# Meeting rows of a two-sided path search gathered by TensorE instead of VectorE

**Profile.** How to read it: one execution, slowest core, us unless ns; L and a number is a source line. 1 busy time by engine, 2 the same in 40 slices (tenths; PEclk the granted TensorE clock), 3 DMA queues, 4 the chain that set the end, 5 groups by cost and what they waited for, 6 DMA issues and landing times.

```text
span 182.2 us, 3483 instructions
## 1 busy us (share of the span) xinstructions
PE 110.1 (60%) x1109; PEld 76.7 (42%) x1109; DVE 154.0 (85%) x737; ACT 105.2 (58%) x195; POOL 40.4 (22%) x101
## 2 busy tenths in 40 slices
PE   6999970000267500000004878999999999989990
PEld 6799960000146200000001334655666666656670
DVE  4999968999999999999999179998898989894441
ACT  3777685899992000053150079878777786877710
POOL 7955894000000000000000000014051322223150
PEclk9999997555555885555555899999999999999999
DMA  4995018300079600010203421005463729193666
GB/s 158 351 351 186 5 14 351 127 0 0 2 244 338 230 0 0 0 60 14 72 14 116 70 37 24 4 0 61 58 62 53 77 45 104 18 112 34 81 66 168
DMA packets 19602, 16.88 MB, mean 93 GB/s; under 512 B 5760, under 2 KB 19200, under 8 KB 19456
## 3 DMA queue, kind: packets, MB, share of 16 engines
q1 hardware_dynamic: 14336, 12.69, 21.5%
q0 software_dynamic: 3808, 3.67, 17.1%
q10 hardware_dynamic: 1440, 0.30, 0.8%
HBM read 7.48 MB, written 9.18 MB: 91 GB/s over the span
## 4 chain that ended last, share of the span: by engine, by line
DVE 43%; PE 30%; DMA 8%; POOL 6%; ACT 3%; issue 3%; SPq 2%; ACTq 1%; DVEq 0%; POOLq 0%
PE y L1330 12%; PE h L1311 8%; DMA X<-in_x_dram 6%; DVE Y L1089 6%; DVE R L873 6%; PE t L1311 4%; DVE A L841 3%; DVE enter L1076 3%; DVE carry L861 3%; DVE bcarry L1075 3%; DVE M L862 3%; PE e L1270 3%; POOL lengths L461 3%; SPq L317 2%; DVE Y L1086 2%
## 5 line engine op out<-in xcount | busy, mean ns | idle before, releaser
L482 POOL DMA_DIRECT2D out_dram<-E x14 | 17.0, 1217 | 129.8 <-DVE E L1060 129.8
L1330 PE MATMUL y<-w2T,XT 128*128 128x256 bf16 x256 | 37.7, 273 | 0.4 <-DVE XT L1050 0.4
L1330 PEld LDWEIGHTS y<-w2T,XT 128*128 128x128 bf16 x256 | 24.9, 98 | 14.7 <-DVE XT L1050 0.7
L1348 PE MATMUL h<-w1T 128*128 128x512 bf16 x21 | 6.5, 463 | 36.5 <-DVE XT L969 36.5
L653 ACT ACTIVATE h_int<-h,b_s 128x512 int16<-128x512 f32 x37 | 25.3, 686 | 4.9 <-PE h L1311 4.3
L1311 PE MATMUL h<-M,w1T 128*128 128x512 bf16 x74 | 21.9, 380 | 0.5 <-ACT M L646 0.4
L659 ACT ACTIVATE code<-Y,shifts 128x640 bf16<-128x640 bf16 x3 | 2.5, 829 | 31.5 <-DVE enter L1076 31.5
L1050 DVE TENSOR_SCALAR XT<-h_int 128x1024 bf16<-128x1024 int16 x28 | 12.1, 439 | 8.6 <-ACT h_int L653 8.6
L1254 PE MATMUL t<-ident_bf,w_raw 128*128 128x128 bf16 x32 | 4.6, 312 | 24.3 <-ACT w_raw L587 22.7
L1348 PEld LDWEIGHTS h<-w1T 128*128 128x128 bf16 x21 | 2.2, 116 | 40.4 <-DVE XT L969 37.3
L653 ACT ACTIVATE h_int<-t,b_s 128x512 int16<-128x512 f32 x19 | 13.0, 686 | 3.3 <-PE t L1311 3.0
(11 more groups left out here) (231 smaller groups left out, 291.2 us busy)
## 6 DMA issues: line engine op xcount, KB each, us to landing
X<-in_x_dram SPq DMA_DIRECT2D x8, 512.0 KB, 9.1
out_dram<-b_s SPq DMA_DIRECT2D x7, 512.0 KB, 5.6
out_dram<-E POOLq DMA_DIRECT2D x14, 256.0 KB, 4.3
w_raw<-in_L_ffn_w_dram SPq DMA_DIRECT2D x2, 1024.0 KB, 5.9
S<-in_ctx_dram SPq DMA_DIRECT2D x1, 512.0 KB, 4.0
out_dram<-E SPq DMA_DIRECT2D x4, 128.0 KB, 3.0
path_dram<-A SPq DMA_DIRECT2D x3, 160.0 KB, 1.8
path_dram<-XT SPq DMA_DIRECT2D x3, 160.0 KB, 1.9
```

The source lines that it names most:

```text
L482: nc.gpsimd.dma_start(tiles_out[:, b:b + 2, quad_of(g), :], res[:, g % 2, 2 * h:2 * h + 2, :], accum_op=ALU.add).then_inc(out_stored[g % 2 ...
L1330: mm = nc.tensor.matmul(bank67[t // 2][:, t % 2, :], hq[:, g % 2, n, t * P:t * P + P], w2T[:, n, :], start=(n == 0 and not bias), stop=(n ...
```

**Timings so far.**

| | before |
|---|---|
| time, median of 3 | 184.52 us (183.7 to 184.53) |
| span of the profiled execution | 182.2 us |
| busy in it: DVE / PE / ACT / POOL | 154.0 / 110.1 / 105.2 / 40.4 us |
| DVE share of the chain that ended last | 43% |
| forward slots with meeting rows, then the reduction to the start | 59.13 to 69.61 us |
| last backward scan starts | 98.91 us |
| last weight copy of ACT before its idle time (22.06 us) | 54.55 us, 1.27 long, two of them |
| f32 weight load 128x128 (L1213), median | 140 ns |
| token matmuls L1201, L1203 | 56.03 to 61.86 us |
| granted TensorE clock, 54.7 to 59.2 / 59.2 to 63.8 us | 0.50 / 0.87 |

**Computes.**

```python
D = pairwise_euclidean(ctx, layernorm(x))                  # 64 x 512 per batch
R[i, j] = D[i, j] + min(R[i-1, j], R[i, j-1], R[i-1, j-1])
path = backtrack(R)                                        # from (63, 511) to (0, 0)
x = x + zeros.at[j_idx].add(ctx[i_idx])
q = fixed_quant(layernorm(x))
x = x + quantised_linear(relu(fixed_quant(quantised_linear(q, w1, b1))), w2, b2)
```

**Patch.** In slots 32 to 38 VectorE no longer adds up the meeting rows; it does the diagonals of slots 30 to 36 there, which before stood among and behind the steps of the reduction. ScalarE makes seven 128x128 diagonal matrices, the identity times `last_row[:, c]`, ahead of its work on the weights. TensorE multiplies each with its row of `R` as soon as that is scanned, all into one PSUM bank, behind the weight transposes and ahead of the token matmuls. VectorE adds the eighth chunk's row with one instruction that reads the PSUM sum, and that waits for the seventh matmul. Seven diagonals are gone from the tail, three are left in it.

```diff
+        lane_of_row = sb("lane_of_row", [P, CH - 1, P])
+        met_rows = bank01[1][:, 0:W + 1]
+        def scan_count(row):
+            return 5 * row - 6
@@ scalar
+            for c in range(CH - 1):
+                nc.scalar.activation(lane_of_row[:, c, :], ident[:, :], ACT.Copy,
+                                     scale=last_row[:, c:c + 1]).then_inc(lanes_marked, 1)
             act.wait_ge(w_loaded, 64)
@@ vector
-            def meeting_row(c):
-                if c == 0:
-                    return nc.vector.tensor_scalar(meet[:, :], R[:, HR, :], last_row[:, 0:1], None, ALU.mult)
-                return nc.vector.scalar_tensor_tensor(out=meet[:, :], in0=R[:, HR + c, :], scalar=last_row[:, c:c + 1],
-                                                      in1=meet[:, :], op0=ALU.mult, op1=ALU.add)
+            def last_meeting_row():
+                return nc.vector.scalar_tensor_tensor(out=meet[:, :], in0=R[:, SLOTS - 1, :], scalar=last_row[:, CH - 1:CH],
+                                                      in1=met_rows, op0=ALU.mult, op1=ALU.add)
...
-                    if s >= HR:
-                        signal(meeting_row(s - HR))
-                    elif s >= 2:
+                    if s >= 2:
                         signal(diagonal(s - 2))
...
-            link(meeting_row(CH - 1))
+            v.wait_ge(rows_met, 1)
+            link(last_meeting_row())
...
-            signal(diagonal(HR - 2))
+            signal(diagonal(HR + 5))
...
-            signal(diagonal(HR - 1))
+            signal(diagonal(HR + 6))
...
-            signal(diagonal(HR + 0))
+            signal(diagonal(SLOTS - 1))
...
-            signal(diagonal(HR + 1))
-            v.wait_ge(step_done, steps[0] - 4)
+            v.wait_ge(step_done, steps[0] - 3)
             signal(nc.vector.tensor_scalar(NL_more[:, :, :], NL[:, HR - 1:SLOTS, :], 1.0, None, ALU.add))
             v.wait_ge(dve_order, own[0])
             link(nc.vector.transpose(bests_T[:, :, :], bests[:, :, :]))
-            signal(diagonal(HR + 2))
             link(nc.vector.tensor_reduce(least[:, :], bests_T[:, 0, :], mybir.AxisListType.X, ALU.min))
-            signal(diagonal(HR + 3))
             link(nc.vector.scalar_tensor_tensor(out=chosen[:, :], in0=bests_T[:, 0, :], scalar=least[:, :],
                                                 in1=bests_T[:, 1, :], op0=ALU.is_equal, op1=ALU.mult))
-            signal(diagonal(HR + 4))
             link(nc.vector.reduce_max(start[:, :], chosen[:, :], mybir.AxisListType.X))
-            signal(diagonal(HR + 5))
-            signal(diagonal(SLOTS - 1))
-            signal(diagonal(HR + 6))
@@ tensor
+            pe.wait_ge(lanes_marked, CH - 1)
+            for c in range(CH - 1):
+                pe.wait_ge(step_done, scan_count(HR + c))
+                mm = nc.tensor.matmul(met_rows, lane_of_row[:, c, :], R[:, HR + c, :], start=(c == 0), stop=(c == CH - 2))
+            mm.then_inc(rows_met, 1)
             for g in range(2):
                 place_tokens(g)
```

More of the change, by code:

```diff
@@ L252, in align_ffn_kernel @@
         own_marked = sem("own_marked")
+        lanes_marked = sem("lanes_marked")
+        rows_met = sem("rows_met")
         x1_ready = sem("x1_ready")
```

**Estimate beforehand.** The prediction took VectorE's chain of waits through its scans to bound the kernel. Savings of 0.37 + 0.56 + 0.53 = 1.46 us, less 0.15 for the hand-over, gave net 1.3 us: 183.2 us, range 182.5 to 184.2.

**Outcome.** The edit saved 0.74% of the run time.

The changed kernel takes 182.48 us (median of 6, 182.36 to 183.39) against 184.09 us before (median of 6, 183.5 to 184.53): a ratio of 0.9926, 95% interval 0.9904 to 0.9948, so 1.36 us less (0.0074 x 184.09; 0.96 to 1.77). The ratio is taken over all runs and not from the two medians, which lie 1.61 us apart, inside the same interval. Its profiled execution has a span of 180.5 us.

The account below looks back on a forecast made before the run.

Parts of the forecast that it names:

- The slots: Seven forward slots on VectorE with diagonals in place of meeting rows take 5.11 us instead of 5.48: 0.37 us less.
- The reduction: After the last forward scan, seven of ten diagonals go: four between links save 0.56 us, three behind the last 0.53.
- The hand-over: TensorE's seventh product after scan 37 barely fits VectorE's slot of some 0.75 us; stall and PSUM read cost 0.15 us.
- ScalarE's copies: ScalarE's seven copies, some 1.6 us in all, end before 59 us.
- One for one to the end: What VectorE saves in its chain, which runs to 98 us, arrives in full at the kernel's end.
- The other side: Hand-over and PSUM operand cost over 1 us, later token matmuls change TensorE's clock at feed-forward start: 185.2 us; slower: chance 0.04.

**Why the prediction was right.**

The forecast was 183.2 us, 1.3 less than a before of 184.52. The measured gain is 1.36 us (0.96 to 1.77), and its parts came out as forecast. The absolute time fits less well: the measured 182.48 lies 0.7 below the forecast, 0.02 under the lower edge of the range (182.5 to 184.2). Of that, 0.4 is the time before, which came out at 184.09 over more runs; the other 0.3 is that the medians differ by 1.61 us and not by 1.3, which lies within the interval of the gain.

**The main cause.** The kernel's seven meeting rows and seven diagonals change places around a wait. In each of the last forward slots VectorE's scan waits for the minimum of neighbours `M` anyway: with nothing between, it starts 0.26 us behind it; with a diagonal 0.27; with a meeting row 0.34; with both 0.47. The place between them holds one short instruction nearly for free. In the reduction to the start cell, a chain in which each instruction needs the one before, the program waits for an instruction first and issues the diagonal then; so it held up the next one by its full 0.13 to 0.14 us, four times, or stood behind the last one, three for 0.53. Moving the meeting rows to TensorE frees the place, moving the diagonals fills it. From the scan of slot 31 to the start mask, the first instruction of the way back, the kernel before takes 10.94 us; TensorE gathering alone 10.57; the diagonals moved alone 10.82; both 9.57. The two steps alone sum to 0.49 us, together they give 1.37, so most of the gain, 0.88 us, exists only when both are made. The times say the same less sharply: on one chip TensorE gathering alone took 0.28 us off (-0.07 to 0.62), the diagonals moved alone added 0.15 (between 0.24 less and 0.51 more), both took 1.16 off (0.75 to 1.58).

**The slots**, forecast 0.37 us for diagonals instead of meeting rows at 0.73 and 0.78 us a slot: right, 0.41 measured.

**The reduction**, forecast 0.56 us for four diagonals between links and 0.53 for three behind the last: right, 1.06 measured against 1.09. The forecast priced a diagonal at 0.14 us here and took whole slots, 0.73 us with a diagonal, from rows there. So it had both prices right without saying why they differ; that a slot with neither would still take 0.71 us, and that the move therefore has to go with the gathering, is what the runs added.

**The hand-over**, forecast at 0.15 us for a stall and the PSUM operand: right in kind, 0.10 measured. From the end of the scan of slot 37 at 63.40 to VectorE's use of the sum at 64.25 is 0.85 us at the half clock, against a slack of 0.75; the estimate was 0.56 for the product plus two semaphore hops of 0.05 to 0.16 each, 0.66 to 0.88. The sum fits, the pieces only in part: the product took 0.69 (63.45 to 64.14) and the hops 0.05 and 0.11. The 0.56 was scaled from the wrong rows: line 1213 is TensorE's transposes, 64 of them with one record each, while the f32 products (lines 1201 and 1203 before, 1344 in the change) show as two weight loads and two matmuls each. That these overlap kept the product near the estimate, which was luck. Without the products and the wait the kernel is not faster by anything that the timing resolves (182.58 against 182.66 us), and the 0.10 is seen in the trace alone. The PSUM operand costs nothing that shows: 0.28 us for the instruction, as from SBUF.

**ScalarE's copies**, forecast at 1.6 us and off the path: 2.14 us, and off the path, since they put off only the weight copies, which ended at 57.88 us, 1.3 ahead of the first product.

**One for one to the end**, forecast because VectorE's chain runs on to the last backward slot: the start mask came 1.34 us earlier, the last backward scan 1.31, the time fell by 1.36. The profiled span fell by 1.7 (182.2 to 180.5), and the 0.4 beyond lies behind the backward slots; a second profiled execution of the changed kernel lacks it. From the last backward scan to the end it is 83.3 us before and 82.9 and 83.3 in the two of the change, so that 0.4 is the spread from one execution to the next.

**The other side**, that the hand-over and a changed TensorE clock cost the gain: the clock did stay at 1.2 GHz longer (0.50 granted in 59.2 to 63.8 us, before 0.87), but of TensorE's work there only the seven products bear on the path: moving the token matmuls by 5.7 us changed nothing that the timing resolves. At the start of the feed-forward part, 100 to 102 us, the granted clock was 0.66 before and 0.58 and 0.97 in two executions of the change, and from 102 to 104 it was 1.00 in all three, so no loss there goes with the change.

The Trainium skill's page "VectorE: DVE Perf Modes", section "Rules for kernel authors", says of chained operations: "Minimize op *count*, not sems". Read as a price for each operation, 0.20 us here from the start of a meeting row to the next instruction, the seven meeting rows taken off VectorE alone would have given about 1.4 us. The run that did so gave 0.28 us of time and 0.37 in the trace, so this case does not agree: here it was the place of an instruction against the waits, more than the count, that set the time, and the measurement decides.

**What to carry to other kernels.**

On an engine whose chain alternates an operation and its dependant, look for two prices of the same small instruction: next to nothing in the gap between a producer and the consumer that waits for it (0.01 to 0.02 us here), its full issue time where the wait is already over (0.14). Fill each such gap with one short instruction, and move to another engine what doesn't fit; neither step need show much without the other. A hand-over to another engine costs only what its latency exceeds the slack by, here 0.10 us: 0.85 against 0.75.

One cheaper step was left untried. The waits of the reduction are gaps of the same kind: its last links start 0.22 to 0.28 us apart with nothing between. By the prices above, the four diagonals that stood between links, issued ahead of the wait instead of behind it, would cost 0.02 us or less each instead of 0.14; that is an estimate of 0.5 us gained without TensorE. No run shows it.

**What the runs showed of the hardware.**

- An f32 matmul of 128x65 with its 128x128 weights shows as two loads of about 310 ns and two matmuls of about 434 ns (line 1344, 14 records for seven products), with starts overlapping; the last one ran from 63.45 to 64.14. A whole hand-over, from the end of the scan that feeds it to VectorE's use of the sum, took 0.85 us at 1.2 GHz.
- Seven such products in 4.6 us kept TensorE busy for 4.41 us by its records, and the granted clock stayed at 0.50 all the while. In the same stretch (59.2 to 63.8 us) the token matmuls of 256 and 512 columns had 0.87 in the kernel before, where they began at 56.03, but 0.51 in the kernel without products, where they began at 58.20; so the low level here is not shown to come from the products being small.
- VectorE's f32 `meet` instruction of 128x65 took 0.28 us with its second tensor from PSUM and 0.28 with it from SBUF, and the next instruction started 0.32 and 0.31 us behind it: the PSUM operand had no price that shows.
- A 128x64 f32 comparison between two instructions of VectorE that do not wait held up the next by 0.13 to 0.14 us, though its record is 0.22 us long; an instruction that waits for the one ahead started 0.26 us behind it, and the comparison fitted into that wait for 0.01 us.
